# Causal scores as two 64-row products into two banks

## The diff under test

The keys are stored two heads to a half: heads 0 and 1 on partitions 0 to 63, heads 2 and 3 on partitions 64 to 127, both in columns 0 to 223. The scores of a step are two products, each on 64 rows of the array and 224 columns, the one into the first bank of the sequence, the other into the second. Steps 0 and 1 (and 2 and 3) share the pair of banks, one in the first 224 columns of each, the other in the next 224. The mask of step t reads both banks, and waits for both steps of its pair (`t // 2 * 2 + 2`); step 2 waits for the second mask, and the first two sets of transposes for the fourth. The issue orders of the engines are as before.

```diff
-        KPT = sb2("KPT", [P, NKV * S])
+        KPT = sb2("KPT", [P, 2 * S])
...
-                    ins = dve.tensor_copy(KPT[u][rows, r * S:(r + 1) * S], PS[rows, 2 * u + 1, 0:S])
+                    ins = dve.tensor_copy(KPT[u][rows, r % 2 * S:(r % 2 + 1) * S], PS[rows, 2 * u + 1, 0:S])
...
-                    dve.wait_ge(parts[u].cs_ps, t + 1)
+                    dve.wait_ge(parts[u].cs_ps, t // 2 * 2 + 2)
                     v = CS[u][:, t * G * S:(t + 1) * G * S]
-                    step(dve.scalar_tensor_tensor(v, PS[0:S, 2 * u + t % 2, 0:G * S], CSCALE, MASK[:].rearrange("p r k -> p (r k)"),
-                                                  ALU.mult, ALU.add))
+                    step(dve.scalar_tensor_tensor(v.rearrange("p (b n) -> p b n", b=2), PS[0:S, 2 * u:2 * u + 2, t % 2 * 2 * S:(t % 2 + 1) * 2 * S],
+                                                  CSCALE, MASK[:].rearrange("p (b r) k -> p b (r k)", b=2), ALU.mult, ALU.add))
...
-                    if t >= 2:
-
-                        pe.wait_ge(causal_step[u], MASKED_STEP + t - 2)
-                    pe.matmul(PS[0:S, 2 * u + t % 2, 0:G * S], QPT[u][:, t, :], KPT[u][:], start=True, stop=True).then_inc(parts[u].cs_ps, 1)
+                    if t == 2:
+
+                        pe.wait_ge(causal_step[u], MASKED_STEP + 1)
+                    for r, rows in enumerate(halves):
+                        ins = product(PS[0:S, 2 * u + r, t % 2 * 2 * S:(t % 2 + 1) * 2 * S], [(QPT[u][rows, t, :], KPT[u][rows, :])])
+                    ins.then_inc(parts[u].cs_ps, 1)
                 for t in range(GQ):
                     yield f"{AB[u]}.cpT{t}"
                     if t < 2:
-                        pe.wait_ge(causal_step[u], MASKED_STEP + t + 2)
+                        pe.wait_ge(causal_step[u], MASKED_STEP + 3)
```

## What the kernel has to compute

```python
k = jnp.repeat(k, groups, axis=2)          # groups = 4 query heads for each key head
scores = jnp.einsum('bqhd,bkhd->bhqk', q, k) * scale
causal = jnp.tril(jnp.ones((S, S), dtype=bool))
scores = jnp.where(causal[None, None], scores, jnp.finfo(scores.dtype).min)
probs = jax.nn.softmax(scores, axis=-1)
attn = jnp.einsum('bhqk,bkhd->bqhd', probs, v).reshape(B, S, NH * HD)
```

## The kernel as it stood

| | |
|---|---|
| median of 3 runs | 226.63 us (226.63 to 227.85) |
| profiled execution: time / span of its slowest core | 226.82 / 225.1 us |
| TensorE matmul busy | 212.4 us (94%), 1605 instructions |
| TensorE weight load busy | 173.6 us (77%) |
| VectorE busy | 126.3 us (56%), 322 instructions |
| ScalarE busy | 97.8 us (43%) |
| GpSimd busy | 38.5 us (17%) |
| granted TensorE clock, mean of each core | 0.987 to 0.996 |
| chain that ended last, by engine | TensorE 68%, issue 12%, VectorE 10%, ScalarE 7% |

### One profiled run, no edit

One profiled execution on the slowest core, in us unless ns is written; L12 is line 12 of the kernel. 1 busy time (PEld: TensorE's weight loads), 2 busy tenths in 40 slices (PEclk: granted clock), 3 DMA queues, 4 the chain that ended last, 5 costly groups with the idle time before them and its releaser, 6 DMA issues.

```text
span 225.1 us, 4117 instructions; the slowest of 8 cores (222.6 to 225.1 us)
## 1 busy us (share of the span) xinstructions
PE 212.4 (94%) x1605; PEld 173.6 (77%) x1605; DVE 126.3 (56%) x322; ACT 97.8 (43%) x228; POOL 38.5 (17%) x72
## 2 busy tenths in 40 slices
PE   6999999899999999799989899999999999999991
PEld 6776888888985777456547798787899999999980
DVE  1049551926669877997993564774452525253223
ACT  0735185036497797876898212393201011000000
POOL 8953020402001211212002322000200000000001
PEclk9999999969999999999999999999999999999998
DMA  6999630000567931600000702453700163351001
GB/s 130 262 316 294 175 91 3 1 0 22 131 209 266 293 133 17 262 3 1 3 1 0 281 1 86 197 194 100 268 1 0 26 256 135 147 210 69 3 0 41
DMA packets 9887, 26.05 MB, mean 116 GB/s; under 512 B 1870, under 2 KB 5906, under 8 KB 8332
## 3 DMA queue, kind: packets, MB, share of 16 engines
q1 hardware_dynamic: 9706, 25.40, 35.4%
q10 hardware_dynamic: 162, 0.39, 0.6%
HBM read 23.25 MB, written 0.23 MB: 104 GB/s over the span
## 4 chain that ended last, share of the span: by engine, by line
PE 68%; issue 12%; DVE 10%; ACT 7%; POOL 1%; POOLq 0%
PE psum L1185 33%; PE psum L1568 8%; PE psum L1436 5%; PE psum L1405 4%; PE psum L1358 3%; PE psum L1449 3%; ACT QS L738 3%; PE psum L1210 2%; DVE MX L973 2%; PE psum L1507 2%; PE psum L1194 2%; DVE sel L832 1%; PE psum L1486 1%; DVE SM L1075 1%; PE psum L1419 1%
## 5 line engine op out<-in xcount | busy, mean ns | idle before, releaser
L973 DVE TENSOR_REDUCE MX<-psum 112x1 f32<-112x375 f32 x64 | 33.2, 543 | 9.6 <-PE psum L1405 9.4
L760 ACT ACTIVATE TH<-psum 128x448 f32<-128x448 f32 x16 | 8.7, 543 | 55.6 <-PE psum L1185 55.6
L1157 DVE SCALAR_TENSOR_TENSOR HG<-TH,psum 128x448 f32<-128x448 f32 x16 | 9.9, 620 | 35.0 <-ACT TH L760 35.0
L1185 PE MATMUL psum<-H2T,FF_RAW 128*128 128x112 f32 (+1 forms) x192 | 28.0, 302 | 0.0
L1185 PEld LDWEIGHTS psum<-H2T,FF_RAW 128*128 128x128 f32 x192 | 26.9, 191 | 0.6 <-ACT H2T L803 0.3
L749 ACT ACTIVATE STAGE<-psum 125x448 f32<-125x448 f32 x48 | 23.7, 540 | 4.1 <-PE psum L1436 3.4
L1405 PE MATMUL psum<-KS,QS 128*112 128x376 f32 x64 | 22.9, 400 | 0.8 <-DVE MX L973 0.5
L1436 PE MATMUL psum<-QS,KS 128*125 128x448 f32 x48 | 17.6, 416 | 1.4 <-ACT QS L738 0.9
L1185 PE MATMUL psum<-H2T,LATE_RAW 128*128 128x112 f32 x128 | 15.5, 275 | 0.0
L1405 PEld LDWEIGHTS psum<-KS,QS 128*112 128x112 f32 x64 | 10.7, 176 | 6.0 <-DVE MX L973 3.4
L1185 PEld LDWEIGHTS psum<-H2T,LATE_RAW 128*128 128x128 f32 x128 | 15.2, 192 | 0.2
(11 more groups left out here) (212 smaller groups left out, 391.3 us busy)
## 6 DMA issues: line engine op xcount, KB each, us to landing
FF_RAW<-in_w13P SPq DMA_DIRECT2D x6, 1024.0 KB, 6.2
IN_RAW<-in_w13P SPq DMA_DIRECT2D x3, 1024.0 KB, 6.1
KS<-KHL SPq DMA_DIRECT2D x24, 94.0 KB, 2.3
LATE_RAW<-in_w13P SPq DMA_DIRECT2D x2, 1024.0 KB, 6.5
PD_RAW<-in_e_w2P SPq DMA_DIRECT2D x3, 512.0 KB, 7.0
KV_RAW<-in_e_w2P SPq DMA_DIRECT2D x3, 512.0 KB, 6.9
CTX_RAW<-in_e_w2P SPq DMA_DIRECT2D x3, 512.0 KB, 7.0
FF_RAW<-in_w1T SPq DMA_DIRECT2D x1, 1024.0 KB, 9.1
```

Source lines behind the costliest of these rows:

```text
L760: act.activation(TH[q % 2][:], PM[:, 2 * (q % 2), 0:EC * S], ACT.Tanh, scale=0.5).then_inc(tanh_sb, 1)
L973: dve.tensor_reduce(MX[:, G * g + j:G * g + j + 1], MB[u][c][h % 2][0:S, 0:SK], AX, ALU.max, negate=True).then_inc(mx, 1)
L1157: dve.scalar_tensor_tensor(HG[q % 2][:], TH[q % 2][:], 1.0, gate, ALU.add, ALU.mult).then_inc(hg_sb, 1)
L1185: ins = pe.matmul(o, l, r, start=(t == 0), stop=(t == len(parts) - 1))
```

## On the chip

Change in run time: +4.4%.

| | before | after |
|---|---|---|
| median | 226.97 us (226.63 to 227.85, 4 runs) | 236.94 us (236.32 to 238.01, 4 runs) |
| ratio | | 1.0441, 95% interval 1.0409 to 1.0473 |
| profiled execution: time / span of its slowest core | 226.82 / 225.1 us | 238.01 / 236.1 us |
| TensorE matmul busy | 212.4 us | 216.8 us |
| VectorE busy | 126.3 us | 126.2 us |

The kernel became 10 us slower: 4.4%. Runs in which the cores of one die took longer than the others, at a lower clock, are left out of the ratios and ranges.

The account below looks back on a forecast made before the run. The prediction took VectorE's masks and maxima to bound sequence A's causal scores and TensorE to bound sequence B's; 226.63 + 1.8 + 0.4 = 228.8, less a little slack, gave 228.6 us, range 227.2 to 230.0.

Parts of the forecast that it names:

- The direction: Whole kernel: slower, 228.6 us from 226.63; chance of slower by over 1% 0.44, within 1% 0.50, faster 0.06.
- sequence A's causal scores: Sequence A's causal scores: 1.8 us more on VectorE's chain, with TensorE idle for most of it.
- sequence B's: Sequence B's causal scores: 0.4 us more, from the last transposes, with the TensorE wait offset by cheaper products.
- the wait of the masks for their pair: Causal scores: each mask reads both banks, so the first mask needs the second scores; 0.5 us late in sequence A.
- the last transposes wait some 0.4 us more: End of sequence B's causal scores: the last transposes wait about 0.4 us more, added to the sum.
- B's 1.7 us of waiting: Sequence B: TensorE waits about 1.7 us for the second mask ahead of the third scores.
- 1.5 us of cheaper products: Scores of each sequence: 64-row products on opposite halves run side by side, 1.5 us less TensorE time.
- the third mask 1.3 us late: Sequence B's causal scores: the third mask is 1.3 us later, after TensorE's wait for the second mask.
- the second scores start 0.37 us earlier: Sequence A: the second scores, which started at 109.38, start 0.37 us earlier and end 0.65 us later.
- the first mask 0.5 us late: Sequence A: the first mask starts at 109.7 in place of 109.17, 0.5 us late.
- the third mask 1.8 us late: Sequence A: the third mask starts near 113.4 in place of 111.6, 1.8 us on VectorE's chain.
- the distance of the products: Scores on TensorE: a pair of 64-row halves takes about 0.37 us in place of 0.75.

## Review

### Why the prediction was wrong

The change took 10.0 us more (226.97 to 236.94); the forecast was 2 us more, range 227.2 to 230.0. The direction held, the size was five times too small.

By stage: at the full clock sequence A's causal scores took 3.6 us more, where the forecast had 1.8, and sequence B's 3.0 us more, where it had 0.4. The half clock that TensorE was granted behind its gaps cost 3.1 us, where it had nothing. Together that is 9.7 of the 10.0 us.

**The main cause of the outcome: the two engines now wait for each other.** A mask reads both banks that two steps share, so it waits for both steps, the third scores wait for the second mask, and the first transposes for the fourth. The kernel before with these waits and its own full products took 238.1 us: all of the loss without any of the new products. With the change itself, its clock kept at 1.00 in the score stages by products that nobody reads in TensorE's gaps, the two stages took 12.87 and 13.09 us in place of 9.3 and 10.1: 6.6 us. The Trainium skill, "PSUM — Partial Sum Buffer", section "PSUM bank collisions raise a hardware error", says that two engines may not access one bank and quadrant at the same time, even in different columns. By this rule a half-filled bank can't be read while its other half is written; no run here tried it.

**A step that failed: the wait of the first transposes was left out of the sum.** The prediction counted the wait of the masks for their pair and that of the third scores, and then set the end by "the last transposes wait some 0.4 us more". In the diff the first two sets of transposes wait for the fourth mask in place of the third and the fourth. The kernel before with that wait alone took 229.8 against 226.9 us; 2.3 of the 2.9 us lie in the two score stages, 1.2 us in each, at the full clock. In the trace of the change it is the largest gap in B: 2.17 us.

**Sequence B: the cheaper products did not pay for the waits.** The prediction let B's 1.7 us of waiting be eaten by 1.5 us of cheaper products, and gave B 0.4 us. Put into the kernel before, with its full products and at the full clock, the waits of the masks and of the third scores cost B 2.7 us, and with the transposes' wait 4.1 us (14.17 against 10.1); the cheaper products gave back 1.1 of them (13.09). The prediction set the third mask 1.3 us late; it came 1.8 us late (5.61 against 3.79 us after the first scores product, clock 1.00), and then the first transposes came 2.9 us late (7.73 against 4.80), with the rest of the stage's products behind them in TensorE's order. From there to the products with the values it takes 5.3 us before and 5.4 after, so nothing was made up. In a stage where TensorE has no idle time behind the wait, the delay of its next instruction is the loss.

**Sequence A: the mechanism was right and the term too small.** Forecast was that the second scores start 0.37 us earlier, the first mask 0.5 us late and the third mask 1.8 us late. At the full clock, with the gaps filled, the second scores started 1.25 us after the first, against 1.26 before, so nothing was gained there; the first mask was 0.9 us late, and the third started 5.83 us after the first scores product, against 3.43 before: 2.4 us late. On the slowest core of the change the clock was down as well, and the third mask was 4.0 us late (7.39 us). On top came the transposes' wait, and the stage ended 3.6 us late even at the full clock.

**The clock was not in the sum at all.** In the change's trace the granted clock fell from 1.00 (2.4 GHz) to 0.50 (1.2 GHz) in A on every core, and in B on seven of eight. Filling the gaps took the kernel from 236.9 to 234.6 us, although it added work. By the stage lengths the half clock costs 1.7 us in A and what follows it and 1.4 us in B, about 3 of the 10 us. On the slowest core it was 0.50 from 114 to 122 us in A, and behind B's gap of 2.17 us eight records of a 112-column product took 1.91 us where they took 1.06. The Trainium skill, "TensorE: Matmul & The Clock Gate", section "HAM oscillation — how this bites in real kernels", tells of the same turn in a kernel that waits for transfers: a wait between bursts of matmuls brings the array back to the half clock, and the next burst starts slow. The trace agrees on the turn, with shorter waits: there they are of 3 to 5 us, here in A, for VectorE, of 1.91 us.

**What was right.** The direction was right, and so was the distance of the products: eight records of two steps take 1.01 us, where four records of the same two steps took 1.73, and at (1.01 - 0.64)/4 = 0.09 us from one to the next a step costs 0.37 us in place of 0.75. But that holds inside a run of such products alone. A step that stands between other products frees TensorE 0.57 us after its start, in place of 0.75 (in B at the full clock, after and before), so B saved 0.6 + 2 x 0.18 = 1.0 us and not 1.5. Nor are the products a loss: with 64-row products in B alone, and banks enough for the masks and third scores to wait as before, the kernel took 228.1 us. B took 0.4 us more than before: its first transposes started 0.6 us earlier, and the loss came behind them, at a wait that the borrowed banks brought. There VectorE's masks and maxima carried the chain of waits; a mask takes 0.62 us before and after. The Trainium skill, "TensorEngine Tiling (Array Packing)", section "PSUM Bottleneck", puts it so: "Tiling speeds up TensorE but not PSUM evacuation". The trace agrees with 0.37 against 0.62 us.

### What to carry to other kernels

Splitting a product over the two banks of a pipeline leaves each result waiting for both of them. Where the reader was fed by taking turns on those banks, write down for each instruction of both engines what it waits for before and after, down to the next user of the banks (here the transposes), before any saving on the products is counted. On an engine that is busy through the rest of the stage, a new wait is lost in full unless other work can move into the gap, and the cheaper instructions pay only what they measure between their neighbours: here 1.1 us against 4.1. Ask of each new gap, too, what the granted clock does behind it.

### What the runs showed of the hardware

The clock is not a function of the program alone. In one and the same execution of the change, B's stage had gaps of 1.25 and 2.17 us on core 1 and on core 5. On core 1 the clock went to 0.58 in the 4 us behind them, and on core 5 it stayed at 1.00; the first line is core 1's window, the second is core 5's at the same point of the stage (busy times by engine, then the granted clock):

```profile
156.00:160.00 4.00, 3.40 (x17) 3.40 (x18) 2.45 (x9) 1.65 (x5) 0.00 (x0) 0.58 0.86 351
```

```profile
152.00:156.00 4.00, 3.55 (x33) 3.55 (x34) 2.30 (x8) 2.92 (x10) 0.00 (x0) 1.00 0.93 329
```

B took 14.62 us on core 1 and 13.09 us on core 5, and 13.09 us is what it took on every core with the gaps filled. So the price of the half clock in B, 1.5 us, can be read from two cores of one run. In A, with two gaps of about 1.9 us on every core, the clock fell on all eight; on the slowest core it was at 0.50 for about 10 us, from 112.3 to 122.5.
